# Graph message passing: four stage buffers and a new order of transfers on SyncE's queue

### Which function is being tuned?

```python
s_j = silu(s_j @ W1 + b1) @ W3 + b3
rbf = jnp.sqrt(2.0 / R_CUT) * jnp.sin(n * jnp.pi * r / R_CUT) / r
edge_basis = rbf * cutoff @ W2 + b2
split = s_j * edge_basis
s1, s2, s3 = (split[:, :128], split[:, 128:256], split[:, 256:])
v_msg = v_j * s1[:, :, None] + s3[:, :, None] * edge_attr1[:, None, :]
msg = jnp.concatenate([v_msg.reshape(E, 384), s2], axis=1)
x = x + jax.ops.segment_sum(msg, dst, num_segments=N_NODES)
...
h = silu(jnp.concatenate([norm, s], axis=1) @ Wu1 + bu1) @ Wu2 + bu2
...
x = x + jax.ops.segment_sum(msg, dst, num_segments=N_NODES)
```

### What does the change do?

`stage` gets four buffers in place of two, and ScalarE waits for the store four groups back. The first copies of the bias rows and the fill of `radial`'s three rows of ones go to GpSimd's queue. The clearing of `sum_rows` leaves ScalarE's queue and is issued by SyncE just before stack 0. The scratch tiles in `radial` move behind piece 0's columns, so stack 0 no longer waits for them. The store of r moves ahead of the edge loads. The loads of Wu1, bu1 and Wu2 move from before the loop to group NG - 8 (group 45 of 53). The calls of load_stack are renumbered, and each stays behind the same store as before, on the same queue.

```diff
--- before.py
+++ after.py
@@ -25,6 +25,7 @@
 GROUP = 6
 SLOT_PAIRS = 8
 HOTS = 3
+STAGES = 4
 KEY_STEP = 4096
 PARTS = 6
 STACK = (0, 0, 0, 1, 1, 2)
@@ -148,7 +149,7 @@
         next_base = sb("next_base", [P, 1])
         lane_diff = sb("lane_diff", [P, SPAN], F16)
         rounds = sb("rounds", [1, 1], I32)
-        stage = sb("stage", [P, 2, C])
+        stage = sb("stage", [P, STAGES, C])
         stat = sb("stat", [P, NW, 12])
         hot = sb("hot", [P, HOTS, 2, 4, SPAN])
         total = sb("total", [P, 4 * C])
@@ -156,6 +157,7 @@
 
 
         r_rad, r_work, r_side = regions()
+        r_rad.cut(PG // 2)
         wb = r_rad.cut(C3, rows=N_RBF + 3)
         wb_parts = r_rad.cut(3 * C3, BF16, rows=N_RBF + 3).rearrange("p (k f) -> p k f", k=3)
         node_no_i = r_rad.cut(P, I32)
@@ -316,16 +318,13 @@
                 sp.dma_start(wb[N_RBF + i:N_RBF + i + 1, :], b_.rearrange("(a f) -> a f", a=1)).then_inc(S["ld_w2"], 16)
             sp.wait_ge(S["edge_pads"], 1)
             load_rows(r_r, ew, 1, S["ld_r"])
+            sp.wait_ge(S["ld_r"], 32)
+            sp.dma_start(rc_rows[0].rearrange("(g f) -> g f", f=GE), r_r).then_inc(S["r_stored"], 16)
             sp.wait_ge(S["edge_pads"], 5)
             for a, b_, width in ((dst_i, dst, 1), (dst_hi_i, dst, 1), (src_i, src, 1), (ea_r, ea.rearrange("e k -> (e k)"), 3)):
                 load_rows(a, b_, width, S["ld_edges"])
-            sp.wait_ge(S["ld_r"], 32)
-            sp.dma_start(rc_rows[0].rearrange("(g f) -> g f", f=GE), r_r).then_inc(S["r_stored"], 16)
             sp.dma_start(u_uv[:, 0, :], U).then_inc(S["ld_uv"], 16)
             sp.dma_start(v_sb[:, :], V).then_inc(S["ld_uv"], 16)
-            sp.wait_ge(S["w2_split"], 4)
-            for k in range(3):
-                sp.dma_start(bias_parts[k:k + 1, 0:C3], wb_parts[N_RBF + 1:N_RBF + 2, k, :]).then_inc(S["bias_moved"], 16)
 
             def load_r(i):
                 if i:
@@ -347,28 +346,26 @@
             load_r(0)
             sp.wait_ge(S["rc_made"], 1)
             sp.dma_start(rc_rows[1].rearrange("(g f) -> g f", f=GE), coef).then_inc(S["coef_stored"], 16)
+            sp.wait_ge(S["w2_split"], 4)
             for q, k in enumerate(STACK_W):
                 sp.dma_start(w2s[q * N_RBF:(q + 1) * N_RBF, :], wb_parts[0:N_RBF, k, :]).then_inc(S["w2_moved"], 16)
             sp.wait_ge(S["coef_stored"], 16)
             load_coef(0)
+            sp.wait_ge(S["w2_split"], 4)
             for k in range(3):
                 sp.dma_start(w2s[RROWS + k:RROWS + k + 1, :], wb_parts[N_RBF:N_RBF + 1, k, :]).then_inc(S["w2_moved"], 16)
                 sp.dma_start(bias_parts[k:k + 1, C3:2 * C3], wb_parts[N_RBF + 2:N_RBF + 3, k, :]).then_inc(S["w2_moved"], 16)
+            sp.wait_ge(S["dve_const"], 2)
+            sp.dma_start(sum_rows.rearrange("(p b r) c -> p b (r c)", p=P, b=ZB),
+                         zeros_bf[:, :].bitcast(F32).unsqueeze(1).to_broadcast((P, ZB, 256))).then_inc(S["sums_zeroed"], 16)
+            load_stack(0)
             sp.wait_ge(S["w2_moved"], 16 * (PARTS + 6))
             sp.wait_ge(S["bias_moved"], 48)
             sp.wait_ge(S["pool_const"], 10)
-            sp.wait_ge(S["dve_const"], 5)
             sp.wait_ge(S["base_taken"], 1)
             sp.wait_ge(S["ranges_set"], 1)
-            sp.dma_start(radial[RROWS:RROWS + 3, :].rearrange("p (k f) -> p k f", f=2 * P),
-                         ones_bf[:, :].unsqueeze(1).to_broadcast((3, GW // (2 * P), 2 * P))).then_inc(S["bias_rows_set"], 16)
-            load_stack(0)
             load_r(1)
             load_coef(1)
-            sp.dma_start(wu1[:, :, :], Wu1.rearrange("(k p) f -> p k f", p=P)).then_inc(S["ld_weights"], 16)
-            sp.dma_start(bu1c[:, :], bu1.rearrange("(p a) -> p a", a=1)).then_inc(S["ld_weights"], 16)
-            sp.wait_ge(S["filter_made"], NW)
-            sp.dma_start(wu2[:, :], Wu2).then_inc(S["ld_weights"], 16)
             at_reg = sp.alloc_register("first_node")
             sp.wait_ge(S["tables_made"], 4)
             sp.wait_ge(S["sums_zeroed"], 16)
@@ -394,16 +391,24 @@
                         sp.wait_ge(L["stored"], 64 * n)
                     sp.wait_ge(L["sums_taken"], n + 1)
                     for k in range(4):
-                        sp.dma_start(into[:, k, :], stage[k * SPAN:(k + 1) * SPAN, n % 2, :]).then_inc(L["stored"], 16)
+                        sp.dma_start(into[:, k, :], stage[k * SPAN:(k + 1) * SPAN, n % STAGES, :]).then_inc(L["stored"], 16)
                     if n in pieces:
-                        load_stack(pieces[n])
-                        if pieces[n] + 1 < PIECES:
-                            load_r(pieces[n] + 1)
-                            load_coef(pieces[n] + 1)
+                        load_stack(pieces[n] - 1)
+                        if pieces[n] < PIECES:
+                            load_r(pieces[n])
+                            load_coef(pieces[n])
+                    if pieces and n == NG - 8:
+                        load_weights()
                     if pieces and n == NG - 4:
                         load_x()
 
-            store_sums({stores_before(i): i for i in range(1, PIECES)})
+            def load_weights():
+                sp.dma_start(wu1[:, :, :], Wu1.rearrange("(k p) f -> p k f", p=P)).then_inc(S["ld_weights"], 16)
+                sp.dma_start(bu1c[:, :], bu1.rearrange("(p a) -> p a", a=1)).then_inc(S["ld_weights"], 16)
+                sp.wait_ge(S["filter_made"], NW)
+                sp.dma_start(wu2[:, :], Wu2).then_inc(S["ld_weights"], 16)
+
+            store_sums({stores_before(i - 1): i for i in range(2, PIECES + 1)})
             with more_passes(sp), sp.Fori(0, EXTRA) as r:
                 sp.wait_ge(S["pass_done"], 4 * r + 4)
                 sp.sem_inc(S["pass_seen"], 1)
@@ -462,6 +467,9 @@
             pool.wait_ge(S["w2_split"], 3)
             g.tensor_tensor(wb_parts[:, 2, :], wb, wb_parts[:, 1, :], ALU.subtract).then_inc(S["w2_split"], 1)
 
+            pool.wait_ge(S["w2_split"], 4)
+            for k in range(3):
+                g.dma_start(bias_parts[k:k + 1, 0:C3], wb_parts[N_RBF + 1:N_RBF + 2, k, :]).then_inc(S["bias_moved"], 16)
             g.iota(row_i, pattern=[[0, 1]], base=0, channel_multiplier=1).then_inc(S["pool_const"], 1)
             g.iota(lane_i, pattern=[[0, 1]], base=0, channel_multiplier=1).then_inc(S["pool_const"], 1)
             g.iota(key_no_i.rearrange("p (s d) -> p s d", s=NW), pattern=[[KEY_STEP, NW], [1, SPAN]], base=0,
@@ -491,6 +499,10 @@
             then(g.tensor_tensor(lane, lane, lane_k, ALU.add))
             then(g.tensor_scalar(lane_diff[:, :], node_no[:, 0:SPAN], lane, -1.0, ALU.subtract, ALU.mult))
             g.tensor_scalar(stack[:, :], lane_diff[:, :], 0.0, None, ALU.is_equal).then_inc(S["pool_const"], 1)
+            pool.wait_ge(S["pool_const"], 10)
+            pool.wait_ge(S["dve_const"], 4)
+            g.dma_start(radial[RROWS:RROWS + 3, :].rearrange("p (k f) -> p k f", f=2 * P),
+                        ones_bf[:, :].unsqueeze(1).to_broadcast((3, GW // (2 * P), 2 * P))).then_inc(S["bias_rows_set"], 16)
             pool.wait_ge(S["edges_turned"], 5)
             pool.wait_ge(S["span_made"], 2)
             pool.wait_ge(S["r_stored"], 16)
@@ -546,9 +558,6 @@
             for to, from_ in ((w1[:, :], W1), (b1c[:, :], b1.rearrange("(p a) -> p a", a=1)), (w3[:, :], W3)):
                 a.dma_start(to, from_).then_inc(S["ld_table_weights"], 16)
             load_x(0, C3, S["ld_v"])
-            act.wait_ge(S["dve_const"], 2)
-            a.dma_start(sum_rows.rearrange("(p b r) c -> p b (r c)", p=P, b=ZB),
-                        zeros_bf[:, :].bitcast(F32).unsqueeze(1).to_broadcast((P, ZB, 256))).then_inc(S["sums_zeroed"], 16)
             act.wait_ge(S["cos_in"], 1)
             act.wait_ge(S["half_pi_set"], 1)
             a.activation(tmp_b, tmp_a, ACT.Sin, bias=half_pi[:, :], scale=-float(np.pi / R_CUT)).then_inc(S["cos_done"], 1)
@@ -609,6 +618,9 @@
                 elif w == 8:
                     middle_part(0)
             store_table(NW - 1)
+            act.wait_ge(S["w2_moved"], 16 * (PARTS + 6))
+            act.wait_ge(S["bias_moved"], 48)
+            act.wait_ge(S["pool_const"], 10)
 
             act.wait_ge(S["half_pi_set"], 2)
             act.wait_ge(S["pool_const"], 9)
@@ -637,9 +649,9 @@
 
             def take_total(n):
                 act.wait_ge(L["combined"], n + 1)
-                if n >= 2:
-                    act.wait_ge(L["stored"], 64 * (n - 1))
-                a.copy(stage[:, n % 2, :], bank[4 + n % 2][:, 0:C]).then_inc(L["sums_taken"], 1)
+                if n >= STAGES:
+                    act.wait_ge(L["stored"], 64 * (n - STAGES + 1))
+                a.copy(stage[:, n % STAGES, :], bank[4 + n % 2][:, 0:C]).then_inc(L["sums_taken"], 1)
 
             sine_at, high_at, middle_at = piece_pairs(3), piece_pairs(5), piece_pairs(7)
```

### What did one profiled run look like?

How to read it: one execution, slowest core, us unless ns; L and a number is a source line. 1 busy time by engine, 2 the same in 40 slices (tenths; PEclk the granted TensorE clock), 3 DMA queues, 4 the chain that set the end, 5 groups by cost and what they waited for, 6 DMA issues and landing times.

```text
span 740.4 us, 12776 instructions
## 1 busy us (share of the span) xinstructions
PE 500.0 (68%) x4224; PEld 236.5 (32%) x4233; DVE 519.1 (70%) x1179; ACT 382.7 (52%) x714; POOL 385.8 (52%) x379
## 2 busy tenths in 40 slices
PE   3940284477489388288398498388798537679996
PEld 2410131133234143144134144143343224334443
DVE  4660293599499599599689789779889625355283
ACT  2250064285477378189179289278587345362200
POOL 6207166177377477377567667557777023135400
PEclk9555588599699699699789899789899959999999
DMA  8728668479679779878978978968988540000021
GB/s 263 259 96 216 192 168 231 136 221 250 220 237 255 248 233 241 270 213 224 295 222 223 293 250 225 290 213 241 300 265 253 181 145 2 0 1 0 2 86 54
DMA packets 58484, 142.83 MB, mean 193 GB/s; under 512 B 10560, under 2 KB 30538, under 8 KB 58406
## 3 DMA queue, kind: packets, MB, share of 16 engines
q0 software_dynamic: 25120, 102.91, 47.0%
q1 hardware_dynamic: 24710, 27.50, 13.6%
q10 hardware_dynamic: 8576, 11.48, 4.5%
HBM read 119.15 MB, written 12.39 MB: 178 GB/s over the span
## 4 chain that ended last, share of the span: by engine, by line
DMA 27%; PE 23%; DVE 18%; SPq 15%; issue 7%; ACT 7%; ACTq 1%; POOL 1%; DVEq 1%; POOLq 0%
DMA sum_rows<-stage 20%; PE psum L1318 9%; SPq L343 8%; DMA xw<-rc_rows 5%; DVE side L940 4%; SPq L397 4%; PE psum L1287 2%; DVE side L937 2%; PE psum L1216 2%; ACT side L623 2%; ACT side L631 2%; DVE hot L928 2%; DVE work L940 1%; PE psum L1210 1%; PE psum L1201 1%
## 5 line engine op out<-in xcount | busy, mean ns | idle before, releaser
L505 POOL DMA_INDIRECT side<-node_table,src_c x234 | 248.0, 1060 | 134.8 <-PE psum L1216 69.5
L1210 PE MATMUL psum<-side,hot 128*32 128x512 f32 x468 | 132.2, 645 | 61.3 <-ACT stage L642 61.2
L623 ACT ACTIVATE side<-key_no,less_key 128x320 bf16<-128x320 f32 x314 | 159.1, 556 | 4.9 <-DVE less_key L903 3.4
L631 ACT ACTIVATE side<-side,one_f 128x640 bf16<-128x640 bf16 x157 | 128.0, 816 | 33.7 <-PE psum L1192 33.7
L505 POOL DMA_INDIRECT work<-node_table,src_c x80 | 84.4, 1055 | 72.4 <-PE psum L1216 24.3
L1181 PE MATMUL psum<-w2s,radial 123*128 123x384 bf16 x314 | 81.7, 344 | 56.6 <-DVE side L940 25.1
L940 DVE TENSOR_TENSOR side<-side,psum 128x768 f32<-128x768 f32 x117 | 111.3, 952 | 0.0
L1216 PE MATMUL psum<-side,hot 128*32 128x128 f32 x1404 | 106.6, 291 | 0.0
L1192 PE MATMUL psum<-side 128*128 128x320 bf16 x314 | 72.7, 315 | 32.1 <-DVE side L924 18.6
L937 DVE TENSOR_TENSOR side<-side,psum 128x512 f32<-128x512 f32 x117 | 80.2, 686 | 11.1 <-DMA side<-node_table,src_c 11.0
L642 ACT COPY stage<-psum 128x128 f32<-128x128 f32 x53 | 13.6, 256 | 126.6 <-DMA sum_rows<-stage 103.2
(11 more groups left out here) (180 smaller groups left out, 703.1 us busy)
## 6 DMA issues: line engine op xcount, KB each, us to landing
radial<-xw SPq DMA_DIRECT2D x54, 180.0 KB
xw<-rc_rows SPq DMA_DIRECT2D x18, 360.0 KB
side<-node_table,src_c POOLq DMA_INDIRECT x234
sum_rows<-stage SPq DMA_DIRECT2D x212, 16.0 KB
node_table<-work ACTq DMA_DIRECT2D x10, 320.0 KB, 2.5
sum_rows<-zeros_bf ACTq DMA_DIRECT2D x1, 2688.0 KB, 20.9
side<-sum_rows ACTq DMA_DIRECT2D x10, 256.0 KB, 4.9
xw<-in_x SPq DMA_DIRECT2D x1, 2304.0 KB
```

The lines of the kernel that those rows point to most:

```text
L505: g.indirect_dma_start(out=rows[i % SLOT_PAIRS][:, j, :], out_offset=None, in_=node_table, in_offset=bass.IndirectOffsetOnAxis(ap=src_c[:, ...
L623: a.activation(key_off[:, b, j, :], key_no[:, :], ACT.Abs, bias=less_key[:, t:t + 1]).then_inc(L["key_off_made"], 1)
L631: a.activation(key_hot[:, b, :, :], key_off[:, b, :, :], ACT.Relu, bias=one_f[:, :], scale=-1.0).then_inc(L["key_hot_made"], 1)
L1210: mm(bank[b][j * SPAN:(j + 1) * SPAN, :], hot[:, i % HOTS, j, 0, :], rows[s][:, j, 0:4 * C], start=first, stop=True, skip_group_check=True)
```

### What were the times without the change?

| | |
|---|---|
| three timed runs | median 753.5 us (750.7 to 754.06) |
| the profiled execution | 742.23 us, span 740.4 us, granted clock 0.854 |
| VectorE busy | 519.1 us (70%) |
| TensorE matmul busy | 500.0 us (68%) |
| GpSimd busy | 385.8 us (52%) |
| ScalarE busy | 382.7 us (52%) |
| stretch 104 to 580 us: VectorE busy, DMA share | 396.29 us of 476, 0.83 |
| stretch 290 to 313 us: VectorE busy, DMA share | 15.92 us of 23, 0.94 |
| stretch 313 to 348 us: VectorE busy, DMA share | 31.78 us of 35, 0.78 |
| clearing of `sum_rows` on ScalarE's queue | 2688.0 KB, 20.9 us from issue to landing |
| chain that ended last, largest part | the stores of `stage`, 20% of the span |

### What happened to the run time?

The kernel now needs 4.4% less time.

Ten timed runs of each: 714.21 us median (709.64 to 720.94) against 750.01 us (740.56 to 754.83), ratio 0.9557, 95% interval 0.9505 to 0.9609; the ratio is taken over the fast runs alone, so it differs from that of the two medians (0.952). The prediction was 725 us in a range of 703 to 745.

The account below looks back on a forecast made before the run. VectorE was taken to set the loop's pace. From 753.5 us, 20 us came off for its waits behind the stage and 8 us for the earlier stack 0 at the start, giving about 725 us, range 703 to 745.

Parts of the forecast that it names:

- The wait of 103.2 us is not the gain: Message loop: ScalarE's eight waits for stores total 103.2 us, but pace-setting VectorE loses only 23.3 us in seven waits.
- kept 20 us of those: Message loop: all 23.3 us would go, but busy DMA engines delay gathers and r_in somewhat, so 20 us counted.
- the second wait of a cycle: Each 18-pair loop cycle: VectorE's 4.24 us wait behind the stage, after that for r_in, should go with four buffers.
- The wait for r_in stays: Each loop cycle: VectorE's first wait, 3.48 us for the r_in load left behind the same stack, should stay.
- The reason given for a smaller gain: Message loop: DMA engines already 0.94 busy, so gathers and r_in come somewhat later; 20 us kept of 23.3 us.
- The start: Before the loop: stack 0 issued near 34 us, landing near 56 us against 64 us; 8 us counted.
- early traffic: At the start: early loads lose the clearing's 2.7 MB as a rival; within the 8 us, no size of its own.
- the other moves off the path: Weights and the rest of the change: claimed off the path, with no gain counted.

### Why was the prediction right?

**The main cause.** Two separate hold-ups on SyncE's queue were relieved. Going from two to four stage buffers is worth 22 to 23 us by the medians: putting two back in the changed kernel gave 735.89 us against 714.21, and four alone in the kernel before gave 727.99 against 751.24. Taking the fill of the three rows of ones from the place ahead of stack 0 is worth about 9 us: with it back the kernel took 723.36 us, and the first group's sums came 12.7 us later. Together that is some 31 us; the measured gain is 35.8 us in the medians and 30.8 us in the profiled spans. The forecast of 725 us was worked from a median of 753.5 us for the kernel before, whose ten runs gave 750.01.

**The wait of 103.2 us is not the gain: right.** The prediction took VectorE's view and not ScalarE's. ScalarE waited 103.2 us for the stores, but VectorE, which sets the pace, lost only 23.3 us to it. It kept 20 us of those. The loop, from the first copy to `stage` to the last, became 21.6 us shorter, and the buffers measured 22 and 23 us. That the size came out so well is in part luck, as the next paragraph shows.

**Four buffers remove the second wait of a cycle: right. The wait for r_in stays: it doubled.** The prediction had the stall behind the stage go and the wait just ahead of it, for r_in, the load with which VectorE begins the next piece, stay as it was. No wait is put down to a store at the stage any more. But VectorE waits 59.8 us for r_in where it was 30.5, which alone would have taken back all of the 23.3 us. What made up for it were waits of VectorE that the prediction did not count, in the kernel before:

```profile
DVE side L937 <- DMA side<-node_table,src_c: 11.0, 11, 2.0
DVE work L958 <- PE psum L1192: 9.4, 8, 2.1
...
DVE work L937 <- DMA work<-node_table,src_c: 2.9, 3, 1.2
DVE side L924 <- PE psum L1192: 2.2, 7, 0.3
```

Of these 25.5 us, for gathers and for other products of TensorE, 2.8 are left. VectorE's idle time in the loop (its length less its busy time) fell from 83.6 to 65.6 us in all. Part of the growth of the wait for r_in is new: the stack (the six transfers that write a finished piece to `radial`) is issued later behind the stores, and the load of r_in behind it. From the end of VectorE's work on the piece to the stack's issue it was 1.8 us before in two cycles looked at (160.6 to 162.3, 219.3 to 221.0 us) and 7.0 and 5.2 us after (193.3 to 200.3, 251.1 to 256.4 us). That this is because up to four groups' stores can now be outstanding, each waiting for the one before, fits the code but was not tested apart.

**The reason given for a smaller gain was wrong.** The prediction docked 3 us because the DMA engines are 0.94 busy in the stall, so that gathers and r_in would come later. VectorE's waits for gathers fell from 13.9 to 2.8 us. The engines are busy, but they are not the limit of the changed kernel: with the stacks on ScalarE's queue and the same bytes it took 687.45 us, the rate in the loop rose from 252 to 266 GB/s, and no wait for r_in was left after the first cycle. With r_in moved ahead of the stack in the same queue it took 709.86 us, and VectorE's wait only changed its name, from 59.8 us for r_in to 31.8 us for a buffer that the late stack still held. Stores, stack and loads stood in one line; whichever was last was waited for. The Trainium skill, page "DMA: Bandwidth & Descriptors", section "Queues, rings and completion order", says that SyncE and ScalarE each have a ring of their own on every DMA engine and that an engine takes turns between the rings that have work; the two runs fit that but do not show it. Another section of that page, "Issuing engines are not separate DMA queues", says that starting transfers from several engines only saves the issuing time. The runs do not contradict it. Issuing a stack takes SyncE 5 to 6 us, and seven of the eight stacks in the loop are issued directly ahead of a load of r_in; that is 38 us, and the gain was 26.8. In one cycle the load was issued 12.2 us after VectorE's work on the piece with the stack ahead of it, and 2.6 us after it with the stack on ScalarE's queue; 5.1 of these 9.6 us are the issuing. How much the separate ring adds was not measured apart.

**The start: undersized.** The prediction counted 8 us for having the clearing of the sums in place of the fill ahead of stack 0 (the first stack, which TensorE's first basis product waits for), and for lighter early traffic. The first group's sums came 18.5 us earlier. The main mechanism was right: the fill held stack 0. Its size was not. The prediction compared 56 us, when the clearing would land, with 64 us, when the held issue of the stack ended; but 64 us was not the stack's landing, and TensorE began only at 85.89. The change's own clearing had landed near 47 us, before stack 0 was even issued at 51.13, so nothing stood ahead of it, and issue to first product took 12.6 us. The kernel before took 37.3 us. The part about early traffic was wrong as well: with the clearing back at the very start the kernel took 713.33 us, no different. And the prediction had the other moves off the path, which they were not quite: with only the fill put back, stack 0 was still issued at 44.17 us where it was 48.62 before. There r_in, which the first piece needs, was loaded from 12.91 us and not from 16.63; that the store of r now stands ahead of the edge loads is the likely reason, but it was not tested alone.

**Missing from the sum: 9.3 us given back behind the loop.** From the last copy to `stage` to the end it takes 162.3 us where it took 153.0. The next phase starts 16.2 us after the last copy and not 11.9: 4.3 us. In both kernels the last three groups' stores stand behind the 2.5 MB load of x. With two buffers ScalarE's last copy waited for a store itself (1.99 us), with four it did not, so a part of the 4.3 us is a wait that moved behind the copy. The rest is TensorE's clock. The stretch up to the second messages, first of the kernel before and then of the changed one, has the same 154 matmuls and about the same work of the other engines:

```profile
599.30:661.20 61.90, 39.43 (x154) 22.80 (x156) 25.95 (x70) 34.68 (x58) 15.03 (x13) 0.86 0.06 23
```

```profile
563.50:630.40 66.90, 45.19 (x154) 26.26 (x156) 26.12 (x70) 34.63 (x58) 15.29 (x13) 0.77 0.07 23
```

The mean granted clock is 0.77 in place of 0.86, TensorE's work takes 5.8 us more and the stretch 5.0 us. The clock did not differ at first: over the first 40 us after the phase began it was 0.76 and 0.84 in the changed kernel and 0.75 and 0.85 in the kernel before. Then, from 604 to 630 us, the changed kernel had a mean of 0.73 where the kernel before had 0.98 from 640 to 661, so for part of it TensorE was back at the lower of its two levels, 1.2 GHz in place of 2.4. What made the clock fall stays open. TensorE's idle gap ahead of the phase was longer, 15.2 us against 12.1, but the other traces do not bear that out as the cause. In the 21 us that begin 41 us after the phase's first matmul the clock was 0.96 in the kernel before and 0.66 in the changed one; it was also 0.66 after a gap of 11.3 us, with the fill back on SyncE's queue, and 0.85 after one of 18.5 us, with r_in loaded ahead of the stack. Each kernel was profiled once, so it is not shown that the change brings this loss at all. The shortfall at the start (10.5 us in the profiled spans) and the 9.3 us behind the loop have opposite signs, so the forecast of 725 us came nearer than its terms did: that part of the hit is luck.

### What carries over to other kernels?

When a producer stalls on a store, read the gain from the engine that sets the pace, and look for the wait just ahead of it on that engine: more buffers remove one wait and uncover the next on the same queue. Before counting on a reordering within one queue, ask what stands last in it. A new order within the queue moved the wait about (some 4 us gained here, hardly more than the noise); issuing the large transfers from another engine removed it (27 us). A small transfer can be the costly one: 243 KB into three partitions, in front of a stack, was worth more than the move of a 2.7 MB clearing.

### What did the runs show of the hardware?

The fill of three partitions is slow for its size, and small transfers beside it are slow to issue. It moves 243 KB and takes 14.1 us from issue to landing on GpSimd's queue in the changed kernel. SyncE's six small copies to `w2s` then took 11.52 us to issue and 4.53 us in the kernel with the fill issued later, and the load of coef_in was issued at 32.69 us in place of 25.47. The clearing's 2,688 KB took 9.8 us in the same kernel.

VectorE can be held by a GpSimd memset. In the changed kernel two operations meet; their rows, and under them the same VectorE operation in the kernel with the fill back on SyncE's queue, where the memset had ended before:

```profile
32.26 5.44 POOL L511 MEMSET work<- 128x6410 f32 x1 [14.45 <-DMA rc_rows<-work]
...
33.06 5.05 DVE L819 TENSOR_SCALAR xw<-xw,harmonic 120x768 f32<-120x768 f32 x1
```

```profile
29.57 0.61 DVE L820 TENSOR_SCALAR xw<-xw,harmonic 120x768 f32<-120x768 f32 x1
```

The operation takes 5.05 us in place of 0.61 and ends at 38.1 us, 0.4 us after the memset. In the kernel before it also met the memset, near its end (34.0 us): it took 1.44 us and ended 0.4 us after it. Not every operation of VectorE is held, since one that began at 32.47 us, inside the memset of the changed kernel, took its usual 0.68 us. The Trainium skill, page "SBUF — State Buffer", section "SBUF: two separate sides", describes a port pair that GpSimd and some operations of VectorE take in turns for a whole instruction; the trace agrees with that. These 4.4 us lie ahead of stack 0 in the changed kernel, and are a part of the 7 us that it lost before the stack was ready.
